# Dense q/k projections split into high and low f32r terms, restacked through DRAM for f32r scores

## What was changed

The q and k weights are no longer padded: one chunk (a batch and a half of the heads, eight of them) is one 128-row tile of q and one of k. The projected chunk is split into a high f32r term (ScalarE) and a low one (VectorE), written to a scratch tensor in DRAM by four DMAs, and read back by eight into stacks of 64 rows. A stack holds high, high, low of q against high, low, high of k (48 rows) and four more rows for the shift: a one-hot of the head in k, written once by GpSimd, and the negated maxima in q. Two stacks lie in the upper and lower half of the partitions. Scores are f32r matmuls over 48 rows, transposed ones over 52. The maxima, once transposed, are copied to SBUF by ScalarE and put into the stacks by two DMAs a chunk, in place of the addition on VectorE. The scratch writes, stack loads, shift placements and the other loads are issued by the sync engine from order tables of their own, with x_tok, side and w_o loaded later than before. Further, the rounding of the second quantisation's activations and two normalisations a batch (x2, and the outputs of the first three batches) go from VectorE to GpSimd; the clips of the quantised values are dropped, and GpSimd and ScalarE convert them to bf16 in their place. All tables are new. The diff, cut to its core:

```diff
-    ROW = 32
+    ROW = 64
+    DATA = 3 * HD
+    DEEP = DATA + HG
+    CHUNKS = 2 * B
...
-        q_rows = sb("q_rows", [P, B, NG, S], f32)
-        k_rows = sb("k_rows", [P, B, NG, S], f32)
+        head_row = sb("head_row", [P, HG], f32)
+        q_stack = sb("q_stack", [P, 2, 2, HG, S], f32r)
+        k_stack = sb("k_stack", [P, 2, 2, HG, S], f32r)
...
+        shift_rows = sb("shift_rows", [P, S], f32r)
...
-            wqk_hi = sb("wqk_hi", [P, KT, 2, 4, P], f32r, early)
-            wqk_lo = sb("wqk_lo", [P, KT, 2, 4, P], f32r, early)
+            wqk_hi = sb("wqk_hi", [P, KT, 2, 2, P], f32r, early)
+            wqk_lo = sb("wqk_lo", [P, KT, 2, 2, P], f32r, early)
...
+            terms = sb("terms", [P, 3, 2, 2, S], f32r, early)
...
+        scratch = nc.dram_tensor("qk_scratch", (CHUNKS, 2, 2 * HD, 2, HG, S), f32, kind="Internal").ap()
...
-            "proj": (36, 70, 98, 139),
...
+            "proj": (29, 68, 87, 127),
...
-            "burst": (0, 2, 5, 8, 10, 14, 16, 18, 20, 26, 29, 30, 32, 35, 37, 39, 40, 43, 45, 48, 52, 59, 63, 67, 73, 79, 82, 86, 89, 100, 103, 113, 114, 122, 125, 129, 134),
...
+            "burst": (5, 7, 9, 11, 13, 15, 16, 17, 19, 22, 23, 24, 26, 30, 31, 33, 35, 42, 45, 48, 53, 57, 59, 63, 67, 70, 74, 77, 81, 94, 97, 100, 103, 111, 113, 118, 120),
...
+            "shift_copy": (8, 16, 21, 28, 41, 55, 72, 82),
+            "shift_place": (13, 22, 27, 34, 36, 39, 40, 42),
...
+            "hi_write": (0, 2, 8, 9, 12, 14, 17, 18),
+            "lo_write": (1, 3, 5, 7, 11, 16, 20, 21),
+            "stack_load": (4, 10, 15, 19, 23, 26, 32, 37),
+            "cols_load": (6,),
+            "rows_load": (25,),
+            "side_load": (30, 31, 38, 41),
...
+            def write_term(c, term, made):
+                sp.wait_ge(made, c + 1)
+                for e in range(2):
+                    sp.dma_start(scratch[c, e, :, term], terms[:, c % 3, term, e, :].bitcast(f32)).then_inc(chunk_written[c], 16)
+            def load_stacks(c):
+                b, hf = divmod(c, 2)
+                sp.wait_ge(chunk_written[c], 64)
+                if b < 2:
+                    sp.wait_ge(onehot_made, b + 1)
+                else:
+                    sp.wait_ge(turned_done, 4 * (c - 4) + 4)
+                for i in range(2):
+                    q, k = (scratch[c, e, HD * i:HD * (i + 1)].rearrange("d t g s -> d t (g s)") for e in range(2))
+                    first = ROW * i
+                    for stack, src, low in ((q_stack, q[:, 0:1, :].broadcast_to([HD, 2, HG * S]), q[:, 1]),
+                                            (k_stack, k, k[:, 0])):
+                        sp.dma_start(stack[first:first + 2 * HD, b % 2, hf].bitcast(f32), src).then_inc(stacks_loaded[b % 2][hf], 16)
+                        sp.dma_start(stack[first + 2 * HD:first + DATA, b % 2, hf].bitcast(f32), low) \
+                            .then_inc(stacks_loaded[b % 2][hf], 16)
+            def place_shift(c):
+                b, hf = divmod(c, 2)
+                sp.wait_ge(shift_read, c + 1)
+                for i in range(2):
+                    rows = slice(ROW * i + DATA, ROW * i + DEEP)
+                    sp.dma_start(q_stack[rows, b % 2, hf].bitcast(f32),
+                                 shift_rows[rows, None, :].bitcast(f32).broadcast_to([HG, HG, S])) \
+                        .then_inc(shift_placed[b % 2][hf], 16)
...
+            pool.wait_ge(row_loaded, 32)
+            for i in range(2):
+                nc.gpsimd.tensor_copy(k_stack[:, i], head_row[:, None, :, None].broadcast_to([P, 2, HG, S])) \
+                    .then_inc(onehot_made, 1)
...
+            def round_rows(b, width, rounded, made):
+                e = b % 2
+                for i in range(TT):
+                    last = nc.gpsimd.tensor_scalar(scaled[e][:, i, 0:width], scaled[e][:, i, 0:width],
+                                                   qinv[e][:, i:i + 1], ROUND, ALU.mult, ALU.add)
+                last.then_inc(rounded, 1)
+                pool.wait_ge(rounded, b + 1)
+                nc.gpsimd.tensor_scalar(quant[e][:, 0:TT, 0:width], scaled[e][:, 0:TT, 0:width], ROUND, None,
+                                        ALU.subtract).then_inc(made, 1)
...
+                    apply_norm(mid[e], meanvar[e], rstd[e], x2[e], x2_done)
...
+                    apply_norm(pre3, meanvar3, rstd3, y_sb, y_done)
...
+            def high_term(c):
+                act.wait_ge(qk_done, c + 1)
+                if c >= 3:
+                    act.wait_ge(chunk_written[c - 3], 64)
+                nc.scalar.activation(terms[:, c % 3, 0].rearrange("p e n -> p (e n)"), free_banks[c % 2][:],
+                                     ACT.Copy).then_inc(term_hi, 1)
...
+                nc.scalar.activation(quant[e][:, TT:2 * TT, 0:width], scaled[e][:, TT:2 * TT, 0:width], ACT.Copy,
+                                     bias=-ROUND).then_inc(made, 1)
...
+                for c in turns("shift_copy", t):
+                    act.wait_ge(shift_turned, c + 1)
+                    if c:
+                        act.wait_ge(shift_placed[(c - 1) // 2 % 2][(c - 1) % 2], 32 * ((c - 1) // 4 + 1))
+                    nc.scalar.activation(shift_rows[:], pv_ps[:, S:2 * S], ACT.Copy).then_inc(shift_read, 1)
...
+            def low_term(c):
+                dve.wait_ge(term_hi, c + 1)
+                nc.vector.tensor_tensor(terms[:, c % 3, 1].rearrange("p e n -> p (e n)"), free_banks[c % 2][:],
+                                        terms[:, c % 3, 0].bitcast(f32).rearrange("p e n -> p (e n)"),
+                                        ALU.subtract).then_inc(term_lo, 1)
...
-            def clip(b, done, width, made):
-                e = b % 2
-                dve.wait_ge(done, b + 1)
-                low = scaled[e][:].bitcast(i16).rearrange("p t (n two) -> p t n two", two=2)[:, :, 0:width, 0]
-                nc.vector.tensor_scalar(quant[e][:, :, 0:width], low, QMAX, -QMAX, ALU.min, ALU.max).then_inc(made, 1)
...
-            def add_shift(i):
-                b, hf = divmod(i, 2)
-                dve.wait_ge(shift_turned, i + 1)
-                rows = q_rows[:, b, 2 * hf:2 * hf + 2, :]
-                nc.vector.tensor_tensor(rows, rows, pv_ps[:, None, S:2 * S].broadcast_to([P, 2, S]),
-                                        ALU.add).then_inc(shift_added, 1)
...
-            def unit(i):
-                kind, b, hf = UNITS[i]
-                bank = free_banks[i % 3]
-                if i == 0:
-                    pe.wait_ge(pads_made, 2)
+            def project_qk(c):
+                b, hf = divmod(c, 2)
                 pe.wait_ge(x_lo, min(b, 2) + 1)
-                pe.wait_ge(w_lo, 3 if kind == "v" else hf + 1)
-                if i >= 3:
-                    pe.wait_ge(unit_read, i - 2)
-                for n in range(2):
-                    if kind == "v":
-                        toks = slice((TT * b + n) * P, (TT * b + n + 1) * P)
-                        pairs = [((xt_hi[:, k, toks], xt_lo[:, k, toks]), (wv_hi[:, k, :], wv_lo[:, k, :]))
-                                 for k in range(KT)]
-                    else:
-                        c, toks = 2 * (kind == "k") + n, slice(b * S, (b + 1) * S)
-                        pairs = [((wqk_hi[:, k, hf, c, :], wqk_lo[:, k, hf, c, :]),
-                                  (xt_hi[:, k, toks], xt_lo[:, k, toks])) for k in range(KT)]
-                    last = three_products(bank[:, n * S:(n + 1) * S], pairs)
-                last.then_inc(unit_done, 1)
-            for i in range(5):
-                unit(i)
+                pe.wait_ge(w_lo, hf + 1)
+                if c >= 2:
+                    pe.wait_ge(term_lo, c - 1)
+                for e in range(2):
+                    last = three_products(free_banks[c % 2][:, e * S:(e + 1) * S], [
+                        ((wqk_hi[:, k, hf, e, :], wqk_lo[:, k, hf, e, :]),
+                         (xt_hi[:, k, b * S:(b + 1) * S], xt_lo[:, k, b * S:(b + 1) * S])) for k in range(KT)])
+                last.then_inc(qk_done, 1)
...
+            def score(dst, gh, stationary, moving, depth, t):
+                c, h = divmod(gh, HH)
+                b, hf = divmod(c, 2)
+                rows, o = slice(ROW * (h % 2), ROW * (h % 2) + depth), 512 * (h % 2) + t * S
+                return nc.tensor.matmul(dst[:, o:o + S], stationary[rows, b % 2, hf, h // 2, t * P:(t + 1) * P],
+                                        moving[rows, b % 2, hf, h // 2, :], start=True, stop=True)
...
-                    pe.wait_ge(unit_read, unit_of("k", b, h // HH) + 1)
+                    b, hf = divmod(n // 4, 2)
+                    if n % 4 == 0:
+                        pe.wait_ge(stacks_loaded[b % 2][hf], 128 * (b // 2 + 1))
...
-                    pe.wait_ge(shift_added, 2 * m // HH + 1)
+                    b, hf = divmod(m // 4, 2)
+                    if m % 4 == 0:
+                        pe.wait_ge(shift_placed[b % 2][hf], 32 * (b // 2 + 1))
...
```

(77 more changed lines are left out.)

346 lines of the change are left out of this document (158 added, 188 removed), and 14 rows, old and new, of the table STEPS.

## The program it belongs to

```python
q, k, v = x @ w_q.T, x @ w_k.T, x @ w_v.T          # 16 heads of 16
p = softmax(q k^T / 4);  o = p v
x = layernorm(x + o @ w_o.T)                       # attention
x = layernorm(x + expert(x, side[b], ctx[b]))      # two int8-quantised linears with silu(gate)*up
h = fwht(silu(x @ W1.T) * (x @ W3.T))              # 1024 wide, Hadamard transform
x = layernorm(x + h @ W2.T)
```

## Baseline

| | before |
|---|---|
| median of 3 runs | 255.39 us (254.35 to 255.91) |
| profiled execution, its own time | 256.29 us |
| its span in the trace | 254.2 us |
| mean granted clock of TensorE | 0.952 |
| TensorE matmul busy | 212.7 us (84%), 1860 instructions |
| TensorE weight loads busy | 172.9 us (68%) |
| VectorE busy | 170.9 us (67%), 369 instructions |
| ScalarE busy | 109.5 us (43%) |
| GpSimd busy | 66.3 us (26%) |
| chain that ended last | TensorE 65%, VectorE 21%, ScalarE 7%, issue 4%, DMA 2% |

### Its profile

How to read it: one execution, slowest core, us unless ns; L and a number is a source line. 1 busy time by engine, 2 the same in 40 slices (tenths; PEclk the granted TensorE clock), 3 DMA queues, 4 the chain that set the end, 5 groups by cost and what they waited for, 6 DMA issues and landing times.

```text
span 254.2 us, 4622 instructions
## 1 busy us (share of the span) xinstructions
PE 212.7 (84%) x1860; PEld 172.9 (68%) x1860; DVE 170.9 (67%) x369; ACT 109.5 (43%) x163; POOL 66.3 (26%) x61
## 2 busy tenths in 40 slices
PE   0899999973966579794999999899889878887993
PEld 0888888752634354562977778777759777787992
DVE  4338335368468996899967899964479774775344
ACT  4353355545126347542268452347850234311320
POOL 3030000007974953103000434110233220631001
PEclk9999999999599955899799999999999999999999
DMA  6990000045002020020000010001000010001001
GB/s 206 360 311 3 0 3 0 3 139 203 3 1 85 0 83 3 0 62 3 0 4 0 3 62 3 0 0 44 0 4 0 0 43 3 1 3 41 0 3 41
DMA packets 9718, 10.91 MB, mean 43 GB/s; under 512 B 481, under 2 KB 8929, under 8 KB 9697
## 3 DMA queue, kind: packets, MB, share of 16 engines
q1 hardware_dynamic: 9152, 10.09, 12.2%
q10 hardware_dynamic: 544, 0.52, 0.6%
HBM read 9.57 MB, written 1.05 MB: 42 GB/s over the span
## 4 chain that ended last, share of the span: by engine, by line
PE 65%; DVE 21%; ACT 7%; issue 4%; DMA 2%; POOL 1%; POOLq 0%; DVEq 0%
PE ffn_ps L919 15%; PE score_ps L971 11%; PE mlp_ps L919 10%; PE pv_ps L996 6%; PE ffn_ps L1037 5%; DVE rowmax L721 4%; PE mlp_ps L1021 3%; PE mlp_ps L1065 2%; PE turned_ps L919 2%; PE mlp_ps L1016 2%; PE turned_ps L976 2%; DVE o_pair L756 2%; PE score_ps L1037 2%; DMA wqkv_raw<-in_w_qkv 2%; DVE hidden L862 2%
## 5 line engine op out<-in xcount | busy, mean ns | idle before, releaser
L721 DVE TENSOR_REDUCE rowmax<-score_ps 128x4 f32<-128x1024 f32 x32 | 39.0, 1218 | 22.4 <-PE score_ps L971 22.4
L507 ACT ACTIVATE probs<-turned_ps 128x1024 f32<-128x1024 f32 x32 | 32.8, 1025 | 39.0 <-PE turned_ps L976 38.3
L971 PE MATMUL score_ps<-k_rows,q_rows 32*128 32x256 f32 x256 | 38.7, 421 | 10.3 <-DVE rowmax L721 5.1
L976 PE MATMUL turned_ps<-q_rows,k_rows 32*128 32x256 f32 x256 | 38.7, 422 | 1.3 <-ACT probs L507 1.3
L971 PEld LDWEIGHTS score_ps<-k_rows,q_rows 32*128 32x128 f32 x256 | 24.1, 196 | 18.9 <-issue 16.0
L919 PE MATMUL ffn_ps<-x2t_hi,w_hi 128*128 128x256 f32 x100 | 30.7, 307 | 4.0 <-ACT gate L560 2.2
L919 PE MATMUL ffn_ps<-x2t_lo,w_hi 128*128 128x256 f32 x100 | 28.3, 283 | 0.0
L919 PE MATMUL ffn_ps<-x2t_hi,w_lo 128*128 128x256 f32 x100 | 28.2, 282 | 0.0
L919 PEld LDWEIGHTS ffn_ps<-x2t_hi,w_hi 128*128 128x128 f32 x100 | 19.0, 190 | 8.9 <-ACT gate L560 4.4
L976 PEld LDWEIGHTS turned_ps<-q_rows,k_rows 32*128 32x128 f32 x256 | 23.4, 196 | 2.3 <-issue 1.6
L996 PE MATMUL pv_ps<-probs,v_ext 128*32 128x256 f32 x256 | 18.9, 416 | 5.2 <-DVE q_rows L742 3.5
(11 more groups left out here) (181 smaller groups left out, 548.1 us busy)
## 6 DMA issues: line engine op xcount, KB each, us to landing
w_raw<-in_w_gate_up SPq DMA_DIRECT2D x4, 512.0 KB, 4.6
side_t<-in_side_cols SPq DMA_DIRECT2D x1, 1024.0 KB, 8.7
x_tok<-in_x_rows SPq DMA_DIRECT2D x1, 1024.0 KB, 11.4
side_sb<-in_side_rows SPq DMA_DIRECT2D x4, 256.0 KB, 4.7
w_raw<-in_w_down SPq DMA_DIRECT2D x1, 1024.0 KB, 5.2
out_dram<-y_sb SPq DMA_DIRECT2D x3, 256.0 KB, 2.4
wqkv_raw<-in_w_qkv ACTq DMA_DIRECT2D x2, 256.0 KB, 4.6
xt_raw<-in_x_cols SPq DMA_DIRECT2D x2, 256.0 KB, 4.7
```

Of the source, the lines that this page charges most:

```text
L507: nc.scalar.activation(probs[:, n % RING], turned_ps[:].rearrange("p (i n) -> p i n", i=2), ACT.Exp, scale=SCALE).then_inc(exp_done, 1)
L721: nc.vector.tensor_reduce(out=rowmax[:, b % 2, h:h + 2, :], in_=score_ps[:].rearrange("p (h t n) -> p h t n", h=2, t=TT), axis=AX.X, op=AL ...
L971: last_score = nc.tensor.matmul(score_ps[:, o:o + S], q_rows[rows, b, h // HG, toks], k_rows[rows, b, h // HG, :], start=True, stop=True)
L976: last_turned = nc.tensor.matmul(turned_ps[:, o:o + S], k_rows[rows, b, h // HG, toks], q_rows[rows, b, h // HG, :], start=True, stop=True)
```

## Forecast, written ahead of the run

The prediction took TensorE to bound the kernel where the change acts (20 to 40 us), with VectorE busier from 80 to 100 us. It summed 255.4 - 11.5 - 17 + 4 + 6 + 2 = 239 us, between 225 and 254.

## Measured

Slower: a run takes 3.9% more time than it did.

| | before | after |
|---|---|---|
| median, same chip | 254.87 us (254.3 to 255.91) | 265.08 us (263.03 to 266.25) |
| ratio | | 1.0387 [1.0307, 1.0468] |
| span of the profiled execution | 254.2 us | 264.0 us |
| mean granted clock | 0.952 | 0.834 |
| TensorE matmuls: busy, instructions | 212.7 us, 1860 | 202.1 us, 1508 |

The kernel is 10.2 us slower, 3.9%. Times are medians of several executions, and one that was over 1.5% longer than the fastest of its kernel, at a lower granted clock, is left out (three of the four with the clock held up, and one of the four with both costs taken away, whose median with it is 251.24 us). From the page of the kernel after: the span, the busy time of each engine, the chain by engine and by line, and DMA issues of the new scratch (KB each, us from issue to landing).

What follows compares the result with a forecast made beforehand.

Steps and rivals of the forecast that it cites:

- half of the q and k projections: TensorE projections: eight of 16 q or k units go, at 1.44 us each, 11.5 us gained.
- f32r scores: Score matmuls on TensorE: half of the 28 us of chain waits in the scores' first form and about 5 in the second, 17 us.
- first scores that start later: Scores behind the DRAM trip: chunks go out and back, an output trip lands after 2.4 us, start some 4 us later.
- the placements of the shift: Shift on its way to the stacks: eight placements make 19 us in all, of which perhaps a third shows, 6 us.
- where VectorE sets the pace: Stretches paced by VectorE: about 2 us more are lost there.
- half of the scores' share of the chain: Chain of waits at the scores: 28 us in the first form, about 5 in the second; half counted as gained, 17 us.
- The forecast's bounds for the scores' work: Score matmuls on TensorE: 512 fall from 68 to 31 us if two 64-row stacks run side by side, or only to 61.
- GpSimd takes the difference: VectorE loses shift additions, clips and two normalisations a batch, gains eight low terms, ends about 10 us lighter; GpSimd takes the difference.
- The way to the other side that the prediction named: In-order sync queue: placements stall scores for full trip plus copy ahead, emptier TensorE keeps lower clock longer; 262 us, slower chance 0.15.

## Looking back

### Why the prediction was wrong

The forecast was 239 us, between 225 and 254: a relief of 28.5 us (11.5 from half of the q and k projections, 17 from f32r scores) against added costs of 12 us (4 for first scores that start later, 6 for the placements of the shift, 2 where VectorE sets the pace). The kernel took 265.08 us against 254.87, ratio 1.0387 [1.0307, 1.0468]. The sign failed in the costs: against the relief alone (236.3 us) they came to 28.7 us, not 12.

**The main cause: the trip through DRAM, and an operation in the serial chain that moved to GpSimd.** With the scratch writes and stack loads left out the kernel took 257.2 us, 7.9 less. With the layer norm behind the expert put back on VectorE it took 260.3, 4.8 less. With both it took 250.8, 14.3 less and ratio 0.9832 [0.9759, 0.9905] to the kernel before. These two turn the slowdown into a gain; neither does it alone (1.015 and 1.0258). The trip is the larger, and 7.9 is too small for it by some 1.7 us, as an estimate: the run without it filled the q stacks on GpSimd instead, and its first projection started at 12.2 us in place of 10.5.

**The relief was right in kind and too large: 28.5 us forecast, 18.2 measured.** The kernel before with f32r scores (over 32 rows, the change's are over 48) and half of the q and k projections, and nothing else of the change, took 236.34 us against 254.52. TensorE lost 27.8 us of busy time there; a third of it was not on the path. The step that failed took every projection saved and half of the scores' share of the chain as time gained. The gain has one place: the first output projection starts at 47.2 us in place of 67.1, and the way from there to the end stays at 187 us in both. How much comes from each of the two parts was not separated. The forecast's bounds for the scores' work (68 us falling to 31 or 61) rest on a wrong count, which its sum did not use: it kept 512 score matmuls, but the traces have 512 records before and 256 after, two for an f32 matmul and one for an f32r one.

**The trip was priced at its landing time, some 4 us once, and placements at 6 us.** The queue's time was left out. Where one chunk's trip had the queue to itself, with the scores moved early and everything else kept, it took 11.1 us from the first write's issue to the first scores. The sync queue spends 0.42 to 0.67 us on issuing each DMA as a rule, and a chunk has 14 of them: four writes, eight loads, two placements. It issues almost without a pause from 14 to 66 us, in order, and a write that waits for its term holds all behind it. The second chunk's shift was ready at 52.71 us and its placement was issued at 58.29; TensorE stood for 6.74 us. Without the writes and loads the stop was 2.07 us, and the first output projection started at 67.4 in place of 74.4. What the eight placements cost together no run took apart.

**"The first scores start some 4 us later" was 10.3: 16.4 to 26.7 us.** This was not the landing of one trip. Without the trip, and with the q stacks filled by ScalarE, they still start at 24.9 us, in the order tables' place for them. With an early order and no trip they start at 17.1. With the early order and the trip they start at 25.0, and the kernel took 287.3 us: TensorE stands for 10.1 us while ScalarE waits for a scratch write and VectorE works through its weight maxima, and the sync queue then carries the chain from 64.5 to 86.4 us. The trip thus also goes with a late order, of which some 2 us were regained without it (250.8 to 248.4).

**"GpSimd takes the difference", at no price.** VectorE's busy time fell by 7.4 us and GpSimd's rose by 32.6. GpSimd had the time, idle for 8.34 us before the chain of the first batch's normalisation reached it. But that normalisation is a link of the serial chain behind every batch's expert, and GpSimd takes 2.43 to 2.53 us for two tiles where VectorE took 0.75 before the change and 0.63 when it was put back. The way from the first output projection to the end fell from 189.6 to 184.5 us with it.

**The way to the other side that the prediction named came near (262 us), and half of its mechanism is shown.** It had the placements stall the scores behind other DMAs on an in-order queue, and the lower clock last longer. The first did hold the scores. The second is not settled: with 123 extra matmuls in TensorE's gaps the clock rose from 0.59 to 1.00 between 40 and 60 us, and the scores behind the long stop went on at 61.65 us against 61.52, so the clock did not make that stop; further on the extra matmuls took some 13 us of the chain themselves, the span stayed at 263.4 against 264.0, and what the lower clock costs there stays open. Nor is the length of the one queue shown to be enough by itself: with writes, placements and some loads issued from ScalarE and GpSimd the stop fell to 3.05 us, but the time was 265.2 us, since transfers landed later and ScalarE and VectorE were held up. The prediction gave all slower outcomes together a chance of 0.15.

**What stays open.** Of the 28.7 us between the kernel after and the relief alone (265.1 and 236.3), 14.3 are shown to be the trip and the normalisation, and some 2 the order that comes with it. The last 12 lie before the first output projection. Without the trip, with the normalisation on VectorE and with the early order, the first projection starts 3.4 us later than with the relief alone (10.48 against 7.05), the first scores 5.2 later (18.01 against 12.78) and the product with w_o 14.2 later (64.14 against 49.98); from there to the end it is 184.3 and 184.5 us. There are candidates in the trace, none of them tested alone: the split of the weights, which runs slower beside GpSimd's fill (last section), the low terms, which are new work on VectorE, the shift, which goes by a ScalarE copy and a DMA even in the runs without the trip, and TensorE's clock (0.875 on the mean against 0.905).

### What to carry to other kernels

Find first which event the end follows; here it is one batch's first output projection, with some 185 to 190 us behind it in all but one run, so only what moves that event or shortens the way behind it counts. Price a bounce through DRAM by the number of its DMAs on the queue's clock and by what else must pass that queue in order, and not by one landing time. An idle engine is not free for a link of a serial chain: each time round it costs the difference of the two durations or near it (7 us in all estimated here, 4.8 measured). And extra matmuls that hold the clock up tell of the clock only where they stay off the chain themselves; look for their line on it.

### What the hardware showed that was not expected

VectorE's split of the weights slowed while GpSimd copied in SBUF. VectorE of the kernel after, its first three groups (start us, us, line, operation, count), and then GpSimd:

```profile
5.96 3.88 DVE L715 TENSOR_TENSOR wqk_lo<-wqkv_raw,wqk_hi 128x256 fp32r<-128x256 f32 x2 [4.81 <-ACT wqk_hi L555]
9.77 0.67 DVE L724 TENSOR_TENSOR xt_lo<-xt_raw,xt_hi 128x512 fp32r<-128x512 f32 x1
10.37 1.11 DVE L715 TENSOR_TENSOR wqk_lo<-wqkv_raw,wqk_hi 128x256 fp32r<-128x256 f32 x2
```

```profile
5.50 3.98 POOL L441 CAST k_stack<-head_row 128x2048 fp32r<-128x2048 f32 x2 [2.91 <-DMA head_row<-in_head_onehot]
```

Two subtractions of this form take 3.88 us under GpSimd's fill, and the next two 1.11 behind it. The first projection waits for the first two and for the 0.67 us one. With a second fill in the run without the trip, the 0.67 us subtraction took 2.33 and the next two 2.74. The Trainium skill (SBUF — State Buffer, Who interferes with whom) says that a VectorE instruction with two SBUF inputs contends with a GpSimd instruction that reads SBUF; the 3.88 against 1.11 us agrees.

The k loads that GpSimd issued for the first four chunks landed after 4.8 us (128 KB) and 5.2 us (64 KB). Those of the later chunks from the sync queue took 2.9 and 3.2 us in the same run, and all of them from the sync queue 3.0 and 3.1 us in the kernel after. And TensorE was granted 0.50, the 1.2 GHz level, from 100 to 120 us although a matmul was under way for 17.91 of 20 us.
